# A decoder layer on eight cores: attention's projections as three rounded passes, with step orders, mask, smoothing and first loads set anew

## The chip, the cores and the metric

One Trainium2 chip, eight cores, one launch. Each core takes two of the sixteen sequences, through the whole layer; the cores exchange nothing. The metric is the device time of the slowest core, in microseconds (us).

## The reference, cut to what matters

```python
x = x + attn(_layernorm(x), W_Q, W_K, W_V, W_O, ...)       # 16 heads of 128, width 256
#   q, k, v = x W + b; rotary on q and k; masked scores, signed exp, normalised; (attn v) W_O + b_O
x = x + xattn(_layernorm(x), ctx_2048, ...)                # ctx: 1500 rows of 256 per sequence
#   ln -> quantise -> q, k, v, qx projections -> layer norm of each head -> gqa(q, k, v): "core"
#   kx, vx = ctx @ w_kv_x; layer norm of kx rows; gqa(qx, kx, vx): "xout"
#   quantise([core, xout] / proj_smooth) @ wproj
x = x + ffn(_layernorm(x), ...)                            # 16 experts, best 4, gated
```

A core holds 2 x 56 = 112 rows (`T2`) of width 256 (`C`, two halves: `KC`). The projections of attention and of cross attention are cut into chunks of 512 columns (`CH`, four heads, a "quad"): 12 chunks each (`ATTN_CHUNKS`, in the order q, k, v of each quad; `X_CHUNKS`).

## The kernel before

Five engine programs run through four phases, each with its own function: `attention_phase`, `cross_phase`, `context_phase`, `expert_phase`. There are no barriers between them; an engine goes on to the next phase's instructions when its own are issued. Within a phase the order of the steps is a list: every step has a time in units of chunks (constants such as `A_CHUNK_LAGS`, a chunk's number plus a lag), `in_order` sorts them, and each engine walks the one list and issues what is its own. SP's loads have lists of the same kind (`attention_loads`, `cross_loads`, `context_loads`). So a constant that is changed moves an instruction past others in its engine's queue, and everything queued behind it waits with it.

In the attention phase a chunk n goes: `project` (PE: x times weights, plus a bias by a one-row selection, L622) -> `copy` or `values` (ACT) -> `rotate`, `rotated` (POOL and DVE) -> `turn` (PE) -> `turn_read` (ACT). A quad then goes `score`, `mask`, `sign`, `exp`, `sum`, `weigh`, `turn_w`, `mix`, `out`, `add`. The weights of a chunk lie in `k.w[c % 4]`, are loaded by `load_weights` and are used by PE as float32 (L618).

Between these steps PE also works through 48 "key units" (L218): projections of the context's columns whose squares are summed, for the deviations of the key rows. For each four of them one load of `ctxT` is split into a rounded half (`ctx_hi`, ACT L172) and a rest (`ctx_lo`, POOL L186); the unit is then six float32r matmuls of 512 columns, an ACT square (L179) and a DVE sum (L205). 24 units lie in the attention phase (`A_UNIT_PARTS`), 24 in the cross phase (`X_UNIT_PARTS`). Their weights are centred and split first: `key_centre` (DVE L542 to L544), `key_hi` (ACT L452), `key_lo` (DVE L548), two halves.

In the cross phase a quad's scores begin with a matmul that adds the block mask (L993, float32), and `smooth` multiplies the four heads of a mixed quad by a column each, four ACT instructions (L858).

In the context phase there are 14 chunks of scores: `score` (PE L1379), `soft` (DVE L1318), `exp` (ACT L1220), `scale` (ACT L1227), `turn` (PE L1387), `hi` (ACT L1233), `lo` (DVE L1333), and `mix` with the context's rows (PE L1401). Those rows come by `load_C` into two staging buffers, and are split by `ctx_hi` (ACT L1266) and `ctx_lo` (POOL L1292); the load of p waits until the `ctx_lo` of p - 2 is done (L1175). `deviations` (L250) are broadcast loads of 128 rows for a chunk; from chunk 4 on they wait for an earlier `soft`. Towards the end the output projection's weights are loaded in 16 pieces through six buffers and split (`p_hi` ACT L1258, `p_lo` on POOL and DVE in turn, L1171); `mixture` (ACT L1246) and `out` (PE L1412) finish a group of heads.

Of the kernel before, what the change touches and what calls it, by code (L numbers as in the profile page):

```python
# [71 lines left out]
NW = 4  # L72
# [187 lines left out]
def weights_there(pe, k, c):  # L260
    pe.wait_ge(k.w_loaded[c % NW], 16 * (c // NW + 1))
# [45 lines left out]
A_VALUES = 2.05  # L307
A_CHUNK_LAGS = {"copy": 1.07, "rotate": 1.08, "rotated": 1.57, "turn": 1.85, "turn_read": 2.17}
A_HEAD_LAGS = {"score": 2.59, "mask": 3.02, "sign": 4.49, "exp": 4.66, "sum": 5.88, "weigh": 5.94, "turn_w": 5.96, "turn_w_read": 6.72, "mix": 8.34, "mix_read": 9.47, "out": 9.59, "add": 11.1}
A_UNIT_LAGS = {"k_project": -0.03, "k_square": 0.81, "k_sums": 2.52}  # L310
# [5 lines left out]
A_PART_LAGS = {"ctx_hi": -2.65, "ctx_lo": 0.1}
A_TURN_KEYS = {"keys_turn": 5.77, "keys_turn_read": 6.1}

A_WEIGHT_LEAD = 3.51
A_OUT_LOADS = (-2.86, 5.04, 11.93, 12.59)  # L320
A_PART_LOADS = (1.23, 1.85, 4.51, 8.8, 9.24, 11.75)
# [17 lines left out]
def attention_order():  # L339
# [15 lines left out]
def attention_loads():  # L355

    steps = [(c - A_WEIGHT_LEAD, "weights", c) for c in range(NW, NA + NW)]
    steps += [(time, "context", KEY_STAGES + n) for n, time in enumerate(A_PART_LOADS)]
    return in_order(steps + [(time, "out", j) for j, time in enumerate(A_OUT_LOADS)])


def attention_phase(nc, k):
    order = attention_order()
    keys = KeyUnits(k)
    with ExitStack() as ctx:
# [3 lines left out]
        def sig(name):  # L369
            return k.sig(f"a_{name}")  # L370
# [3 lines left out]
        xn, xT = sb("xn", [T2, C]), sb("xT", [128, KC, T2])  # L374
# [21 lines left out]
        normed, x_turned, x_copied = k.normed, k.x_turned, sig("x_copied")  # L396
# [20 lines left out]
        def sync(sp):  # L417
            sp.dma_start(k.x[:], k.d_x).then_inc(x_loaded, 16)
            load_weights(sp, k, 0)
            sp.wait_ge(b_zeroed, 1)  # L420
            for row in (0, LO_ROW):
                sp.dma_start(b_raw[row:row + NA, :], k.d_attn_b).then_inc(b_loaded, 16)
            sp.dma_start(wk_half(wk_raw, 0), wk_half(k.d_ctx_wk, 0)).then_inc(wk_loaded[0], 16)
            keys.load(sp, 0)
            load_weights(sp, k, 1)
            sp.dma_start(k.tables[:], k.d_tables).then_inc(tables_loaded, 16)
            sp.dma_start(wk_half(wk_raw, 1), wk_half(k.d_ctx_wk, 1)).then_inc(wk_loaded[1], 16)
            keys.load(sp, 1)
# [100 lines left out]
        def vector(dve):  # L529
# [7 lines left out]
            for step, n in order:  # L537
                if step == "key_centre":
# [1385 lines left out]
```

## Time and profile before

| | us |
|---|---|
| median of 3 runs | 420.91 |
| lowest, highest | 420.7, 447.02 |
| the profiled execution's own time | 422.29 |
| its span, on the slowest core (6) | 420.5 |
| spans of cores 0 to 7 | 417.4, 409.5, 410.6, 417.8, 419.1, 413.3, 420.5, 411.8 |
| busy on core 6: PE, DVE, ACT, POOL | 375.4, 237.1, 232.0, 144.5 |

The profiled execution is 1.8 us longer than its span and 1.4 us above the median. Its stages on core 6: attention to about 95, cross attention to 185, context to 364, experts to the end.

How to read it: PE is the matmul engine, PEld its weight load, which overlaps it; a matmul's recorded duration also overlaps that of the next, so the spacing of the starts is its cost. Of the clock that the profile calls granted, 1.00 is 2.4 GHz.

### The profile page before, as it was taken

Reading aid. Unit: us, or ns where it says so; the run is one execution under the profiler, and the core shown is the slowest. Engines: PE = TensorE matmul, PEld = TensorE weight load, DVE = VectorE, ACT = ScalarE, POOL = GpSimd, SP = SyncE. Lnnn points to the kernel's source line nnn. Section 1 sums busy time; section 2 is a strip of 40 time slices with the busy share of each in tenths; the row PEclk is TensorE's granted clock in tenths of the full one; section 3 lists DMA queues with packets and bytes.
Section 4 is the critical chain, followed back from the end, with each engine's and each line's share of the span. In section 5 each row is a group of like instructions: output and inputs, shape, how many; then the busy total and the mean of one; then the engine's idle time right before and its main releaser. Section 6 shows DMA issues by size and latency. Waiting matters only on the chain.

```text
span 420.5 us, 5764 instructions; the slowest of 8 cores (409.5 to 420.5 us)
## 1 busy us (share of the span) xinstructions
PE 375.4 (89%) x1947; PEld 299.8 (71%) x1947; DVE 237.1 (56%) x552; ACT 232.0 (55%) x466; POOL 144.5 (34%) x130
## 2 busy tenths in 40 slices
PE   3799999987999999884789999999989986589997
PEld 1366767865666766763679999998889985566775
DVE  3738565626654956622553456428034582759995
ACT  3346655535576958422766665457355573374652
POOL 2223667583535626701211011002130153355640
PEclk9999999999999999798789999999989998969999
DMA  7981540905641210016746423233650038899400
GB/s 208 263 242 60 116 159 26 274 26 83 191 153 50 101 50 1 2 46 154 176 117 200 142 79 99 48 74 100 165 181 0 26 102 239 274 320 364 137 2 11
DMA packets 21132, 53.20 MB, mean 127 GB/s; under 512 B 2816, under 2 KB 7888, under 8 KB 20976
## 3 DMA queue, kind: packets, MB, share of 16 engines
q1 hardware_dynamic: 21104, 52.84, 43.5%
q8 instruction: 16, 0.26, 0.3%
q14 instruction: 12, 0.10, 0.1%
HBM read 52.62 MB, written 0.21 MB: 126 GB/s over the span
## 4 chain that ended last, share of the span: by engine, by line
PE 70%; DMA 10%; ACT 7%; DVE 6%; POOL 3%; issue 2%; SPq 1%; DVEq 0%; ACTq 0%
PE banks L218 16%; PE banks L1401 10%; PE banks L1379 10%; PE banks L1650 6%; DMA sq<-ctx_dram 5%; PE banks L618 5%; PE banks L950 4%; PE banks L1387 4%; PE banks L1667 3%; ACT c_P L1220 2%; DMA sq<-w_dram 2%; DMA d_b_raw<-b_dram 2%; PE banks L982 2%; DMA a_b_raw<-attn_b_dram 1%; PE banks L653 1%
## 5 line engine op out<-in xcount | busy, mean ns | idle before, releaser
L1233 ACT ACTIVATE PT_hi<-banks 125x512 fp32r<-125x512 f32 x42 | 24.2, 594 | 42.1 <-PE banks L1387 42.1
L1333 DVE TENSOR_TENSOR PT_lo<-banks,PT_hi 125x512 fp32r<-125x512 f32 x42 | 28.0, 685 | 34.3 <-ACT PT_hi L1233 34.2
L1292 POOL TENSOR_TENSOR c_c_lo<-sq,c_c_hi 125x768 fp32r<-125x768 f32 x8 | 14.7, 1835 | 89.8 <-ACT c_c_hi L1266 89.8
L1401 PE MATMUL banks<-PT_hi,c_c_hi 125*128 125x256 f32 (+1 forms) x144 | 45.0, 313 | 0.2 <-issue 0.2
L1401 PE MATMUL banks<-PT_lo,c_c_hi 125*128 125x256 f32 (+1 forms) x144 | 44.0, 306 | 0.0
L1401 PE MATMUL banks<-PT_hi,c_c_lo 125*128 125x256 f32 (+1 forms) x144 | 43.9, 305 | 0.0
L179 ACT ACTIVATE sq<-banks 125x512 f32<-125x512 f32 x48 | 28.7, 598 | 23.5 <-PE banks L218 22.1
L1387 PE MATMUL banks<-ident,c_P 128*125 128x128 f32 x168 | 26.1, 289 | 13.9 <-ACT c_P L1227 10.6
L197 POOL TENSOR_TENSOR krs<-kss,mhalf 125x16 f32<-125x16 f32 x12 | 35.9, 2994 | 1.0
L1387 PEld LDWEIGHTS banks<-ident,c_P 128*125 128x125 f32 x168 | 23.7, 197 | 17.5 <-ACT c_P L1227 16.0
L1379 PE MATMUL banks<-cT_hi,q_hi 128*128 128x500 f32 x84 | 35.1, 418 | 0.6 <-ACT rows L233 0.6
L205 DVE TENSOR_REDUCE kss<-sq 125x4 f32<-125x512 f32 x48 | 31.6, 677 | 4.9 <-ACT sq L179 4.8
L1379 PE MATMUL banks<-cT_hi,q_lo 128*128 128x500 f32 x84 | 33.5, 399 | 0.0
L1379 PE MATMUL banks<-cT_lo,q_hi 128*128 128x500 f32 x84 | 33.4, 397 | 0.0
L1227 ACT ACTIVATE c_P<-c_P,c_rsum 128x500 f32<-128x500 f32 x42 | 28.5, 705 | 3.2 <-DVE c_rsum L1328 3.2
L1401 PEld LDWEIGHTS banks<-PT_hi,c_c_hi 125*128 125x128 f32 x144 | 27.7, 193 | 0.8 <-issue 0.6
L1401 PEld LDWEIGHTS banks<-PT_lo,c_c_hi 125*128 125x128 f32 x144 | 27.7, 193 | 0.3
L1401 PEld LDWEIGHTS banks<-PT_hi,c_c_lo 125*128 125x128 f32 x144 | 27.8, 193 | 0.0
L618 PE MATMUL banks<-w,a_xT 128*112 128x512 f32 x48 | 25.8, 664 | 0.5 <-ACT a_xT L449 0.4
L1318 DVE CUSTOM_DVE_ANT_0 c_P<-banks,inv_dev 128x1500 f32<-128x1500 f32 x12 | 20.6, 1719 | 9.1 <-PE banks L1379 9.1
L218 PE MATMUL banks<-wk_hi,PT_hi 128*125 128x512 f32 x48 | 22.6, 472 | 3.0 <-POOL PT_lo L186 3.0
L218 PE MATMUL banks<-wk_hi,cT_hi 128*125 128x512 f32 x48 | 20.4, 425 | 3.1 <-DVE wk_lo L548 3.1
(295 smaller groups left out, 928.9 us busy)
## 6 DMA issues: line engine op xcount, KB each, us to landing
w<-w_dram SPq DMA_DIRECT2D x24, 512.0 KB, 5.2
d_w_raw<-w_dram SPq DMA_DIRECT2D x8, 512.0 KB, 8.0
d_w<-w_dram SPq DMA_DIRECT2D x16, 256.0 KB, 8.3
stageT<-ctxT_dram SPq DMA_DIRECT2D x15, 250.0 KB, 6.2
sq<-ctx_dram SPq DMA_DIRECT2D x8, 375.0 KB
stageT<-proj_w_dram SPq DMA_DIRECT2D x9, 256.0 KB, 4.6
spare<-attn_wo_dram SPq DMA_DIRECT2D x4, 512.0 KB, 7.1
sq<-w_dram SPq DMA_DIRECT2D x4, 512.0 KB, 9.3
```

Source lines behind the costliest of these rows:

```text
L179: act.activation(k.sq[u % 4], k.p_keys[u % 2][0:TT_C], ACT.Square, scale=float(D) ** -0.5).then_inc(k.k_squared, 1)
L197: pool.tensor_tensor(out, sums, half, ALU.pow).then_inc(k.k_powed, 1)
L205: dve.tensor_reduce(out, k.sq[u % 4], AX_X, ALU.add).then_inc(k.k_summed, 1)
L218: ins = pe.matmul(k.p_keys[u % 2][0:TT_C].rearrange("p g e -> p (g e)"), x[:, kc, t0:t0 + TT_C], w[:, kc, half * CH:(half + 1) * CH], star ...
L618: pe.matmul(k.pj[n % 2], xT[:, kc, :], k.w[n % NW][:, kc, :], start=kc == 0, stop=False)
L1227: act.mul(at, at, rsum[:, i % 4:i % 4 + 1]).then_inc(scaled, 1)
L1233: act.activation(k.PT_hi[0:TT_C, SLOT_OF[i], 4 * r:4 * r + 4, :], turned_at(i, r), ACT.Copy).then_inc(PT_hi_done, 1)
L1333: dve.tensor_tensor(k.PT_lo[0:TT_C, at[0], at[1], :], turned_at(i, r), k.PT_hi[0:TT_C, at[0], at[1], :].bitcast(F32), ALU.subtract).then_i ...
L1379: ins = pe.matmul(scores(i)[:, t, :], x[:, kc, b, m * QR:(m + 1) * QR], c[:, kc, :], start=n == 0, stop=n == len(terms) - 1)
L1387: ins = pe.transpose(turned_at(i, r)[:, a, :], P[i % 2][:, j * TT_C:(j + 1) * TT_C], k.ident[:])
L1401: ins = pe.matmul(mixed_at(n, kc), c[:, j, kc * 128:(kc + 1) * 128], p[0:TT_C, slots(n), j, :], start=j == 0 and t == 0, stop=j == NT_C - ...
L1650: pe.matmul(ph[e % NPH][:], x[:, kc, :], w[e % R1][:, kc, :], start=n == 0, stop=False)
```

## The change

1. **Attention's projections.** Instead of float32 matmuls on the weights as loaded, weights and activations are each split into a float32r rounding and a float32r rest, and three products are added: x_hi w_hi, x_lo w_hi, x_hi w_lo, two halves each, so six matmuls. New per chunk: an ACT copy of 128x1024 (`weights_hi`) and a DVE subtraction of 128x1024 (`weights_lo`), whose result takes the place of the loaded weights in `k.w`. The rounded halves lie in three places of `q_lo`. PE waits for `w_hi_done` before a projection's first matmul and for `w_lo_done` before its fifth. x gets one more DVE instruction, once.
2. **Mask.** The identity and block mask of L993 are copied to float32r once (two small ACT copies), and the matmul uses those.
3. **Smoothing** in the cross phase: one DVE multiplication of the quad, reading PSUM, in place of the four ACT instructions.
4. **First loads** are now steps of `attention_loads` and have times: `ctxT` stages 1, 2 and 3 come earlier, the weights of chunks 1 to 3 and the tables later.
5. **Step orders** of all three phases are set anew: 18 units lie in the part of attention beside the projections, where 14 did, 6 behind it, where 10 did; in the context phase both first context loads go ahead of the deviations of chunk 2 and both their splits ahead of the first `exp`; the second sequence's context loads and splits come one to two chunks earlier; the projection's loads come earlier and its splits later.

```diff
+def weights_hi(act, k, c):
+    weights_there(act, k, c)
+    wait(act, k.projected, c - 2)
+    act.activation(k.w_hi(c), k.w[c % NW][:], ACT.Copy).then_inc(k.w_hi_done, 1)
+
+def weights_lo(dve, k, c):
+    dve.wait_ge(k.w_hi_done, c + 1)
+    dve.tensor_tensor(k.w_lo[c % NW][:], k.w[c % NW][:], k.w_hi(c).bitcast(F32), ALU.subtract).then_inc(k.w_lo_done, 1)
...
-A_UNIT_PARTS = ((14, 0.69, 12.12), (10, 12.4, 16.17))
+A_SPLITS = ((12, -0.87, 11.88),)
+A_SPLIT_LAG = 0.44
+A_UNIT_PARTS = ((18, 0.73, 11.53), (6, 11.79, 15.35))
...
-                    weights_there(pe, k, n)
+                    pe.wait_ge(k.w_hi_done, n + 1)
...
-                        pe.matmul(k.pj[n % 2], xT[:, kc, :], k.w[n % NW][:, kc, :], start=kc == 0, stop=False)
+                        pe.matmul(k.pj[n % 2], x_hi[:, kc, :], k.w_hi(n)[:, kc, :], start=kc == 0, stop=False)
+                    if n == 0:
+                        pe.wait_ge(x_lo_done, 1)
+                    for kc in range(KC):
+                        pe.matmul(k.pj[n % 2], x_lo[:, kc, :], k.w_hi(n)[:, kc, :], start=False, stop=False)
+                    pe.wait_ge(k.w_lo_done, n + 1)
+                    for kc in range(KC):
+                        pe.matmul(k.pj[n % 2], x_hi[:, kc, :], k.w_lo[n % NW][:, kc, :], start=False, stop=False)
...
-                    pe.matmul(k.ps, k.ident[0:T2, 0:T2], k.tables[:, T_BLOCK:T_BLOCK + T2].unsqueeze(1).to_broadcast([T2, HC, T2]),
-                              start=True, stop=False)
+                    if n == 0:
+                        pe.wait_ge(block_done, 1)
+                    pe.matmul(k.ps, ident_r[:], block_r[:].unsqueeze(1).to_broadcast([T2, HC, T2]), start=True, stop=False)
...
-                        ins = act.mul(y[n % 2][:, h, :], k.pz[:, h, :], k.rsm[:, HC * n + h:HC * n + h + 1])
+                    dve.tensor_tensor(y[n % 2][:], k.pz, k.rsm[:, HC * n:HC * (n + 1)].unsqueeze(2).to_broadcast([128, HC, T2]),
+                                      ALU.mult).then_inc(smoothed, 1)
...
-C_CONTEXT = (0.7, 2.08, 2.37, 3.85, 9.53, 10.46, 10.83, 11.35)
+C_CONTEXT = (-1.61, -1.05, 2.53, 4.15, 7.98, 9.91, 10.43, 10.87)
-C_SPLIT = ((4, 13.55, 14.8), (10, 15.12, 16.39), (2, 18.26, 18.58))
+C_SPLIT = ((4, 14.07, 14.59), (10, 14.82, 16.94), (2, 18.91, 23.41))
-C_CONTEXT_LOADS = (-0.04, -0.04, 0.44, 2.0, 3.42, 3.85, 9.53, 10.27)
+C_CONTEXT_LOADS = (-0.62, -0.51, 1.69, 1.95, 3.16, 6.71, 8.01, 9.03)
-C_PROJECT_LOADS = ((6, 9.33, 12.34), (10, 14.86, 17.34))
+C_PROJECT_LOADS = ((6, 6.33, 11.59), (10, 11.5, 17.85))
```

## Rows read from the trace of the kernel before

**Rows 1.** The page, part 1: busy us (share) xinstructions of each engine

```profile
PE 375.4 (89%) x1947; PEld 299.8 (71%) x1947; DVE 237.1 (56%) x552; ACT 232.0 (55%) x466; POOL 144.5 (34%) x130
```

**Rows 2.** Busy time by stretch, core 6; last three: granted clock, DMA share, GB/s

```profile
core 6: us, PE busy (x) PEld busy (x) DVE busy (x) ACT busy (x) POOL busy (x), PEclk, DMA share, GB/s
...
20.50:67.50 47.00, 47.00 (x216) 31.85 (x215) 27.80 (x54) 25.48 (x53) 23.91 (x23) 1.00 0.49 136
67.50:95.90 28.40, 25.90 (x137) 20.85 (x135) 13.76 (x29) 14.46 (x31) 18.81 (x14) 1.00 0.37 111
...
110.00:167.00 57.00, 57.00 (x263) 38.58 (x261) 36.31 (x143) 40.14 (x118) 27.39 (x31) 1.00 0.24 81
...
185.00:198.30 13.30, 8.37 (x36) 6.70 (x36) 2.16 (x4) 0.72 (x1) 0.00 (x0) 0.97 0.62 145
198.30:223.00 24.70, 19.57 (x94) 16.52 (x95) 11.87 (x23) 16.88 (x28) 5.45 (x3) 0.81 0.58 140
...
346.00:370.00 24.00, 13.79 (x97) 12.95 (x96) 12.98 (x24) 9.45 (x16) 8.49 (x9) 0.89 0.82 247
```

**Rows 3.** Chain of waits: start us, us, what; pieces of matmuls

```profile
44.80 1.72 PE banks L618 x4
46.75 1.40 PE banks L218 x6
```

**Rows 4.** Timeline of PE at a quad's scores, cross phase: start us, us

```profile
124.30 0.92 PE L993 MATMUL banks<-tables,ident 112*112 112x448 f32 x2
125.05 0.95 PE L996 MATMUL banks<-kTs,qT 128*112 128x112 f32 x8
```

**Rows 5.** Timeline of the kernel's start, several engines: start us, us

```profile
7.52 3.75 PE L618 MATMUL banks<-w,a_xT 128*112 128x512 f32 x4 [0.45 <-ACT a_xT L449]
...
10.26 2.08 DVE L544 TENSOR_TENSOR spare<-spare,a_w_mean 128x1024 f32<-128x1024 f32 x1
...
12.37 1.06 ACT L452 ACTIVATE wk_hi<-spare 128x1024 fp32r<-128x1024 f32 x1 [2.35 <-DVE spare L544]
...
13.46 1.23 DVE L548 TENSOR_TENSOR wk_lo<-spare,wk_hi 128x1024 fp32r<-128x1024 f32 x1 [1.12 <-ACT wk_hi L452]
...
14.83 0.76 PE L218 MATMUL banks<-wk_hi,cT_hi 128*125 128x512 f32 x1 [3.13 <-DVE wk_lo L548]
```

**Rows 6.** Timeline of ACT, cross phase: the smoothing of one quad

```profile
161.47 1.08 ACT L858 ACTIVATE b_y<-banks,rsm 128x112 bf16<-128x112 f32 x4
```

**Rows 7.** Timeline of DVE and ACT at the context phase's start

```profile
191.63 0.21 DVE L1324 TENSOR_SCALAR c_ebias<-qb,c_mx 128x1 f32<-128x1 f32 x1
...
197.58 0.84 ACT L1266 ACTIVATE c_c_hi<-sq 125x768 fp32r<-125x768 f32 x1 [12.66 <-DMA sq<-ctx_dram]
...
203.43 1.71 DVE L1318 CUSTOM_DVE_ANT_0 c_P<-banks,spare 128x1500 f32<-128x1500 f32 x1
...
206.77 1.54 ACT L1220 ACTIVATE c_P<-c_P,c_ebias 128x1500 f32<-128x1500 f32 x1
```

**Rows 8.** Chain of waits: the two context loads that it holds (issue, us to landing)

```profile
186.28 11.19 DMA sq<-ctx_dram
...
294.30 9.39 DMA sq<-ctx_dram
```

**Rows 9.** Busy time by stretch, while the context loads alone are in flight

```profile
196.00:200.00 4.00, 0.00 (x0) 0.00 (x0) 0.02 (x1) 2.37 (x3) 1.41 (x1) 0.70 0.32 126
```

**Rows 10.** Timelines of ACT and PE behind the second of these loads

```profile
303.71 0.84 ACT L1266 ACTIVATE c_c_hi<-sq 125x768 fp32r<-125x768 f32 x1 [6.53 <-DMA sq<-ctx_dram]
...
305.91 0.67 PE L1387 MATMUL banks<-ident,c_P 128*125 128x128 f32 x4 [2.05 <-DVE PT_lo L1333]
```

**Rows 11.** Chain of waits: eighteen matmuls of 384 columns, twice

```profile
306.60 4.95 PE banks L1401 x18
...
312.93 3.17 PE banks L1401 x18
```

**Rows 12.** Timeline of PE before the last group's output

```profile
354.57 2.90 PE L1412 MATMUL banks<-c_UT,c_wv 128*128 128x112 f32 x12 [4.10 <-ACT c_UT L1246]
```

More of the change, by code:

```diff
@@ L302, in in_order @@
     return [(name, n) for time, name, n in sorted(steps, key=lambda step: step[0])]
[L307 to L310, printed above, removed]
-A_UNIT_PARTS = ((14, 0.69, 12.12), (10, 12.4, 16.17))
-A_POWER_LAG = 4.96
-A_CONTEXT = {"key_centre": (-5.22, -0.67), "key_hi": (-1.0, 1.09), "key_lo": (-1.69, 1.94)}
-A_SCALES = 6.4
[L316 to L321, printed above, removed]
+A_VALUES = 2.14
+A_CHUNK_LAGS = {"copy": 0.41, "rotate": 1.42, "rotated": 1.73, "turn": 1.73, "turn_read": 2.27}
+A_SPLITS = ((12, -0.87, 11.88),)
+A_SPLIT_LAG = 0.44
+A_HEAD_LAGS = {"score": 2.25, "mask": 3.28, "sign": 4.39, "exp": 4.74, "sum": 5.27, "weigh": 5.6, "turn_w": 5.35, "turn_w_read": 6.88, "mix": 8.02, "mix_read": 9.17, "out": 9.58, "add": 11.18}
+A_UNIT_LAGS = {"k_project": -0.08, "k_square": 0.96, "k_sums": 2.7}
+A_UNIT_PARTS = ((18, 0.73, 11.53), (6, 11.79, 15.35))
+A_POWER_LAG = 5.12
+A_CONTEXT = {"key_centre": (-8.72, -0.28), "key_hi": (-0.95, 1.3), "key_lo": (-2.97, 1.92)}
+A_SCALES = 6.4
+A_PART_LAGS = {"ctx_hi": -3.84, "ctx_lo": -0.1}
+A_TURN_KEYS = {"keys_turn": 5.51, "keys_turn_read": 6.31}
+A_FIRST_LOADS = {"x": -9.42, "biases": -7.62, "tables": -3.7, "vectors": -2.48, "out_bias": -1.7}
+A_FIRST_WEIGHTS = (-9.19, -3.76, -3.07, -1.97)
+A_KEY_LOADS = (-6.37, -3.65)
+A_WEIGHT_LEAD = 4.49
+A_OUT_LOADS = (-1.65, 6.6, 13.59, 18.35)
+A_PART_LOADS = (-6.0, -4.52, -3.51, -2.6, 0.11, 4.21, 7.94, 11.26, 13.43)
 def spread(*parts):
@@ L344, in attention_order @@
         steps += [(times[UNITS_N * n] + lag, name, n) for name, lag in A_PART_LAGS.items()]
+    for c, at in enumerate(spread(*A_SPLITS)):
+        steps += [(at, "weights_hi", c), (at + A_SPLIT_LAG, "weights_lo", c)]
     for i in range(HC):
@@ L355, in attention_loads @@
 def attention_loads():
-    steps = [(c - A_WEIGHT_LEAD, "weights", c) for c in range(NW, NA + NW)]
-    steps += [(time, "context", KEY_STAGES + n) for n, time in enumerate(A_PART_LOADS)]
-    return in_order(steps + [(time, "out", j) for j, time in enumerate(A_OUT_LOADS)])
+    steps = [(time, name, 0) for name, time in A_FIRST_LOADS.items()]
+    steps += [(c - A_WEIGHT_LEAD, "weights", c) for c in range(NW, NA + NW)]
+    for name, times in (("weights", A_FIRST_WEIGHTS), ("keys", A_KEY_LOADS), ("context", A_PART_LOADS), ("out", A_OUT_LOADS)):
+        steps += [(time, name, n) for n, time in enumerate(times)]
+    return in_order(steps)
 def attention_phase(nc, k):
@@ L448, in scalar @@
                     act.wait_ge(x_turned, 1)
-                    act.activation(xT[:], k.tp[:, 0:KC, :], ACT.Copy).then_inc(x_copied, 1)
+                    act.activation(x_hi[:], k.tp[:, 0:KC, :], ACT.Copy).then_inc(x_hi_done, 1)
+                if step == "weights_hi":
+                    weights_hi(act, k, n)
                 if step == "key_hi":
@@ L545, in vector @@
                                       ALU.subtract).then_inc(wk_centred, 1)
+                if step == "weights_lo":
+                    weights_lo(dve, k, n)
                 if step == "key_lo":
```

125 lines of the change are left out of this document (67 added, 58 removed).

## The prediction

> **What bounds the kernel now.** I read the page's busy times first: PE is busy for 375 us of 420.5, no other engine for more than 57% [rows 1]. So where PE has no gap, only PE's own work counts, and where it has one, the question is who ends it. Busy time by stretch separates the two [rows 2]. From 20.5 to 67.5 (attention's projections) and from 110 to 167 (most of the cross phase) PE has no gap, with DVE, ACT and POOL at 60%, 50 to 70% and 50%. The gaps lie elsewhere: some 3 us before the first key unit, 2.5 between 67.5 and 95.9, 5 between 185 and 198.3, another 5 up to 223 at a granted clock of 0.81, and 10 between 346 and 370. The chain of waits then names what ends them, and two of its pieces are loads of context rows, 11.19 and 9.39 us from issue to landing [rows 8].
>
> **The change, part by part.** The sum is made against the profiled execution's own 422.3 us (span 420.5 plus 1.8), which is 1.4 above the median of the runs shown.
>
> *Projections on PE.* Four recorded float32 matmuls of a chunk take 1.72 us, six float32r matmuls of the same 512 columns 1.40 [rows 3]. The new projection is six of the latter: 0.32 saved. PE is without a gap over chunks 2 to 11, and chunk 1 nearly so, so eleven of them count: **-3.5**. The bias matmul is as it was.
>
> *What feeds them.* ACT gets a 128x1024 copy per chunk (1.06, as L452), DVE a 128x1024 subtraction (1.23, as L548) [rows 5], and between 20.5 and 67.5 there are ten of each. Four more key units lie there, with a square and a sum each, about 0.6 and 0.7 by the same 512 columns. DVE goes from 27.8 to 27.8 + 12.3 + 2.7 = 42.8 us, ACT from 25.5 to 25.5 + 10.6 + 2.4 = 38.5. PE's stretch becomes 47 - 3.2 + 4 x 1.40 = 49.4. Both stay below it, at 87% and 78%, but they are queues in a fixed order: behind `weights_lo` on DVE stand the cosine product, the sums and the mask, for which POOL, ACT and in the end PE wait. In the new order three or four PE steps (some 4 us) lie between two projections, and `copy`, `weights_hi` and `weights_lo` (0.6 + 1.06 + 1.23 = 2.9) fit behind the one and ahead of the other, with about 1 us left where a context split stands between them. The cover is thin, so I take **+2.5** for waits that PE will show here, between 0 and 11 (1 us per chunk). The engines' relief afterwards (six fewer sums and squares behind the projections, where PE waits 2.5 us) is taken at nothing: fewer units there also mean less to fill the chain of the last quads. Its bound from below is -2.5.
>
> *The start.* Now the first projection runs at 7.5, before the key weights are there, in time that PE would idle anyway; at the pace of PE's first matmuls, about half the later one, four take 3.75 us [rows 5]. In the new order it cannot: on ACT `weights_hi` 0 stands behind `key_hi` 0 (12.37 + 1.06 = 13.4) and ends at 14.5; on DVE `weights_lo` 0 stands behind `key_lo` 0 (14.7) and ends at 15.9. Two of the six matmuls and the bias then remain, at that pace about 1.7, so the first unit starts at 17.6 instead of 14.83, 2.8 late. The projection of chunk 1 has its weights by then: `key_centre` 1 (1.2 + 0.2 + 1.2) and `weights_lo` 1 end at 19.8. If PE reaches its full pace no later than now, part of the 2.8 comes back. **+2.5**, between 1.5 and 4. The loads' new order costs nothing in this sum: the context's first stage keeps its place, and the key weights of the second half, behind 250 KB more, are wanted only at 15.9.
>
> *Mask.* The two float32 matmuls of L993 take 125.05 - 124.30 = 0.75 [rows 4]; one float32r matmul of 448 columns is 0.20, by 1.40 / 6 for 512 [rows 3]. Four quads, PE without a gap: **-2.2**. The two copies are hidden, since `block_done` is wanted some twenty steps later.
>
> *Smoothing.* ACT loses 1.08 per quad [rows 6], DVE gains about 0.6. Neither is the bound between 110 and 167, PE is: nothing, within 1 either way.
>
> *Context, start.* `soft` 0 is ready at 191.84, but ACT's queue holds `ctx_hi` 0 ahead of `exp` 0, and its load landed at 197.5; `exp` 0 then began at 198.3 [rows 7]. The load had gone out behind 750 KB of deviations. Now both context loads go first, at 185.5 and 185.8, but both splits stand ahead of `exp` 0. With only such loads in flight the DMA engines are 0.32 busy and move 126 GB/s [rows 9]: 375 KB takes 3.0 us, two take 6.1. With some 2 us until data moves, the second lands at 193.7, and `exp` 0 starts about 195.0 instead of 198.3: -3.3. Chunk 1 gains again: `soft` 1 stood behind `lo` (0,0) and began 5.1 us after `exp` 0, and `ctx_hi` 1 stood ahead of `exp` 1; now `soft` 1 follows `sum` 0. ACT's own work between the two exponentials (1.7 + 0.2 + 3 x 0.65 + 3 x 0.5, about 1 of waits) is 6.4, against 8.4 now: -2. I take **-5**. The bounds: if the second load takes the 9.39 us of the other row, `exp` 0 starts at 196, and nothing comes on top: -2.3; if it lands with the first, at once after `soft` 0, -5.8 and 2 more: -7.8. Next late is then the load of part 2, behind the deviations of chunk 3.
>
> The Trainium skill's page "DMA: Bandwidth & Descriptors", section "Why a DMA increments its semaphore by 16 and not by 1", says that a DMA is split over the largest number of engines up to 16 that divides its outermost dimension. A context load has 125 partitions, which makes 5 of 16, and the 0.32 agrees. Were the same loads split over all 16, at 126 / 0.32 = 394 GB/s, both would land in about 1.9 us, `exp` 0 would follow `soft` 0 at once, and the sum would be 3.1 us lower.
>
> *Context, middle.* `ctx_hi` 6 held ACT's queue for 6.53 us, and with it `hi` (10,0); PE idled 2.05 and then ran its next eighteen matmuls in 4.95 instead of 3.17 [rows 10, 11]. The load was issued at 294.3, after the deviations of chunk 12. In the new list load 6 follows those of chunk 10 and load 7 those of chunk 11, two chunks and one chunk earlier, and each wait that they keep (`ctx_lo` 4 and 5) is done earlier too. Load 7, which takes over load 6's place in front of `hi` (10,0), goes out about 8 us before the old issue and is wanted about 11 us after its own; it lands after 9.4. **-3.8**, between 0 and that.
>
> *Context, end.* `mixture` 5 stands on ACT behind `p_hi` 13, which waits for loads, which wait for `p_lo` of six before; PE idled 4.10 for it [rows 12]. Now `p_hi` starts 4 to 5 us later, but six pieces lie ready, and DVE no longer has `quantise` 4 between its `p_lo`. By 0.6 per `p_hi`, 1.3 per `p_lo` on POOL and 4 us per load I get `p_hi` 13 at about 350 to 351 instead of 354, and the experts' first weights, issued behind the last piece, 1.5 earlier. Against it `mix` (4,3) now stands directly ahead of `out` 4, with `mixture` 4 between (0.9). **-1.5**, between -4 and +1.
>
> Sum: -3.5 + 2.5 + 2.5 - 2.2 - 5 - 3.8 - 1.5 = -11.0. 422.3 - 11.0 = 411.3, or as a median of such runs 409.9: **410**.
>
> **Rivals.** *The splits starve PE.* Each `weights_lo` has to be done 0.9 us after its projection starts, on a DVE that is 87% full. For it: DVE's 128x1024 product beside a POOL split took 2.08 instead of 1.23 [rows 5], and POOL is half busy. With ten at 2.08 DVE has 27.8 + 20.8 + 2.7 = 51.3 us to do in PE's 49.4, and DVE is the bound. Against it: DVE's order leaves each split a place of its own. The place is PE's wait ahead of the fifth matmul; from 1 us per chunk on, the 13.5 us that the other terms bring are gone but for 2.5, and from 1.25 the kernel is slower. At 2 us per chunk (+22 instead of +2.5): 429.5. The Trainium skill's "GPSIMD Engine Reference", section "Key points", states the contention for DVE instructions with two SBUF inputs; `weights_lo` is one, and the 2.08 agrees.
>
> *Context gains stay away.* If landing times, not places in the queue, set the start (-2.3), the earlier loads only meet the deviations elsewhere (middle 0), and the end stays: 410 + 2.7 + 3.8 + 1.5 = 418, within 2%. For it: of the 6.53 us that ACT waited in the middle PE showed only 3.8, and a landing of 11 us would leave load 7 no slack [rows 8, 10].
>
> *The three passes save nothing* and the waits are 6: 410 + 3.5 + 3.5 = 417.
>
> **How the numbers follow.** My forecast 0.55. Starved PE 0.2, half of it mild (near 418), half at or beyond the old time, 0.1 of that over 2% slower. Context gains away 0.15, passes without gain 0.1. Faster by over 2% means below 412.5, slower above 429.3; 2% is about what a measurement of this kernel can tell. Some of the forecast's own spread lies above 412.5 and some of the rivals' below: 0.55 faster, 0.33 same, 0.12 slower. The range goes from 402 (context start and end at their best bounds, 5.3 below the sum, and the supply at nothing, 2.5) to 421, which takes in the two mild rivals and leaves out the starved one. The likeliest case alone: 405 to 415.
>
> **What would show it.** Right: L618's successor spaced 0.23 per matmul; first unit near 17.6; PE without gaps over 1 us from 21 to 70; `exp` 0 about 10 us after the last query step, not 14; no wait of ACT on a context load near `hi` (10,0); `mixture` 5 within 2 us of its `mix`. Wrong: PE gaps ended by `w_lo` at most chunks, DVE over 90% busy in attention, ACT still waiting over 5 us for a context load.

## The result, and the profile after

| | before | after |
|---|---|---|
| median of 4 runs of each, in turn on one chip, us | 422.11 | 416.29 |
| lowest, highest of after | | 415.99, 419.23 |
| the profiled execution's own time | 422.3 | 416.31 |
| its span, on the slowest core | 420.5 (core 6) | 414.4 (core 7) |

The ratio is 0.9883, 95% interval 0.9851 to 0.9915: faster by 1.2%, less than the 2% line, where 2.6% was forecast. In some executions a part of the cores shows a lower granted clock and the time is some per cent longer; the ratios leave these out, and the trace of `ctx112_again` below, which is one of them, is read on cores 4 to 7 alone. The page, part 1, of the kernel after:

```profile
PE 361.0 (87%) x1967; PEld 296.5 (72%) x1967; DVE 254.6 (61%) x569; ACT 239.5 (58%) x464; POOL 151.9 (37%) x130
```

PE has 14 us less to do than in [rows 1], but the span fell by 6 only. Busy time by stretch, core 7, in the stretches of [rows 2] (the last is moved by 3 us with the kernel):

```profile
20.50:67.50 47.00, 43.61 (x216) 34.22 (x215) 37.54 (x57) 31.57 (x58) 24.56 (x21) 0.96 0.48 139
67.50:95.90 28.40, 27.54 (x153) 22.61 (x152) 19.61 (x35) 16.03 (x35) 21.57 (x17) 1.00 0.32 102
110.00:167.00 57.00, 55.58 (x257) 38.36 (x256) 39.32 (x148) 38.39 (x108) 27.48 (x30) 1.00 0.37 104
185.00:198.30 13.30, 8.40 (x36) 6.70 (x36) 2.16 (x4) 0.84 (x1) 1.80 (x1) 0.97 0.83 170
198.30:223.00 24.70, 18.11 (x93) 15.03 (x94) 11.74 (x23) 16.73 (x26) 3.65 (x2) 0.81 0.53 142
343.00:367.00 24.00, 15.02 (x106) 13.53 (x105) 12.61 (x29) 11.55 (x18) 11.68 (x11) 0.81 0.92 289
```

PE now has 3.4 us of gaps beside the projections and 1.4 in the cross phase, where it had none, the granted clock beside the projections is 0.96 for 1.00, and the two stretches at the context's start, 185 to 223, hold 26.5 us of PE's work where they held 27.9: the gap that the forecast wanted smaller is larger. To see each term by itself, the table takes from each core's trace the first or last start of a few lines, and gives the median over the eight cores of the time between them. "Query rows" is the last of ACT's copies that make the context phase's deviation rows (L233); it is the last thing before the context phase that the context's start needs.

| us | before | after | change | forecast |
|---|---|---|---|---|
| start to first key unit (L218) | 15.2 | 17.7 | +2.5 | +2.5 |
| to the bias matmul of attention's last projection (L622, L656) | 51.8 | 59.2 | +7.3 | +4.6 (four units more, 5.6; -3.5; +2.5) |
| to the cross phase's first projection | 41.3 | 35.1 | -6.2 | -5.6 (four units fewer) |
| to the last query rows | 73.8 | 71.4 | -2.3 | -2.2 |
| to `exp` 0 | 13.1 | 16.3 | **+3.2** | **-3.3** |
| `exp` 0 to the last `exp` | 133.2 | 127.3 | -5.9 | -5.8 |
| to the last add of the experts | 82.4 | 82.2 | -0.2 | -1.5 |
| query rows to the end | 229.1 | 226.1 | -3.0 | -10.3 |

(Medians of single stretches do not add up exactly; the median core's last add came at 412.6 before and 409.0 after, the slowest core's at 417.7 and 411.7. The median core's last query rows came at 182.8 in both.)

Five units more, not four, start ahead of the last projection in the new order, 18 where 13 did, and one unit fewer starts behind the cross phase's first projection, 16 where 17 did. Counted so, the forecast for the second row was +6.0.

The slowest core sets the time, and its terms are not those of the median. From core 6 before to core 7 after, the last query rows stay at 184.6, the stretch to `exp` 0 grows by 2.8 us, that to the last `exp` shrinks by 8.7, and the rest by 0.1: the 6.0 us that the kernel gained.

The timelines of ACT and PE of the kernel after, core 7, at the context's start, and the load in the chain of waits:

```profile
194.44 0.84 ACT L1303 ACTIVATE c_c_hi<-sq 125x768 fp32r<-125x768 f32 x1 [9.55 <-DMA sq<-ctx_dram]
200.36 0.84 ACT L1303 ACTIVATE c_c_hi<-sq 125x768 fp32r<-125x768 f32 x1 [5.08 <-DMA sq<-ctx_dram]
201.11 1.53 ACT L1257 ACTIVATE c_P<-c_P,c_ebias 128x1500 f32<-128x1500 f32 x1
```

```profile
203.73 1.22 PE L1424 MATMUL banks<-ident,c_P 128*125 128x128 f32 x4 [10.19 <-ACT c_P L1264]
```

```profile
185.73 14.61 DMA sq<-ctx_dram
```

Here is where the gain went. `soft` 0 is done as early as before (`ebias` at 191.63 in both profiled cores), the two context loads are issued first, at 185.4 and 185.7, and they land 9 and 14.6 us later. Both splits (L1303) stand ahead of `exp` 0 on ACT, so `exp` 0 waits for the later of the two and PE waits 10.19 us. Busy time by stretch between the first landing and the second has the DMA engines 0.99 busy, at 200 GB/s:

```profile
194.40:200.40 6.00, 0.00 (x0) 0.00 (x0) 0.00 (x0) 0.88 (x2) 1.80 (x1) 0.76 0.99 200
```

SP's timeline shows what flies with them:

```profile
185.41 0.74 SPq L1213 DMA_DIRECT2D sq<-ctx_dram  x2
186.19 1.88 SPq L250 DMA_DIRECT2D inv_dev<-deviation_rows  x2
188.11 1.00 SPq L1216 DMA_DIRECT2D stageT<-ctxT_dram  x2
189.16 1.12 SPq L250 DMA_DIRECT2D inv_dev<-deviation_rows  x2
190.32 0.75 SPq L1216 DMA_DIRECT2D stageT<-ctxT_dram  x1
191.12 3.51 SPq L1216 DMA_DIRECT2D c_stage<-ctxT_dram  x1
197.27 6.12 SPq L1213 DMA_DIRECT2D sq<-ctx_dram  x2
```

In the middle PE's gap behind `ctx_hi` 6 is gone. Busy time by stretch, first the kernel before (core 6), then after (core 7):

```profile
297.00:311.00 14.00, 11.94 (x59) 11.15 (x58) 4.12 (x8) 6.54 (x11) 3.65 (x2) 0.88 0.63 180
```

```profile
297.00:311.00 14.00, 14.00 (x80) 13.18 (x79) 5.97 (x13) 6.18 (x10) 1.83 (x1) 1.00 0.51 133
```

### The profile page after: what moved, and what is told of

Read it like the earlier page. It is cut to its first block, busy times and chain, and to the rows that moved or that the text cites. A ratio compares the mean times of both kernels' runs of the same rounds, so it can differ in the third digit from the quotient of the medians.

```text
span 414.2 us, 5830 instructions; the slowest of 8 cores (407.8 to 414.4 us)
## 1 busy us (share of the span) xinstructions
PE 361.0 (87%) x1967; PEld 296.5 (72%) x1967; DVE 254.6 (61%) x569; ACT 239.5 (58%) x464; POOL 151.9 (37%) x130
## 4 chain that ended last, share of the span: by engine, by line
PE 66%; DMA 9%; DVE 9%; ACT 7%; POOL 3%; issue 2%; SPq 2%; DVEq 0%; ACTq 0%
PE banks L218 13%; PE banks L1438 11%; PE banks L1416 11%; PE banks L1687 6%; PE banks L1424 4%; PE banks L986 4%; DMA sq<-ctx_dram 4%; PE banks L1704 3%; DMA spare<-ctx_wk_dram 3%; ACT c_P L1257 2%; PE banks L687 2%; DMA d_b_raw<-b_dram 2%; DMA sq<-w_dram 2%; PE banks L645 1%; PE banks L649 1%
## 5 line engine op out<-in xcount | busy, mean ns | idle before, releaser
L1424 PE MATMUL banks<-ident,c_P 128*125 128x128 f32 x168 | 25.1, 281 | 13.4 <-ACT c_P L1264 12.4
L1416 PE MATMUL banks<-cT_hi,q_hi 128*128 128x500 f32 x84 | 35.1, 418 | 0.6 <-ACT rows L233 0.6
L1424 PEld LDWEIGHTS banks<-ident,c_P 128*125 128x125 f32 x168 | 23.1, 191 | 17.1 <-ACT c_P L1264 15.2
L179 ACT ACTIVATE sq<-banks 125x512 f32<-125x512 f32 x48 | 28.7, 599 | 10.2 <-PE banks L218 9.4
L1257 ACT ACTIVATE c_P<-c_P,c_ebias 128x1500 f32<-128x1500 f32 x14 | 21.7, 1548 | 7.6 <-DVE c_ebias L1361 7.6
L986 PE MATMUL banks<-w,b_xq 128*112 128x512 f32 x48 | 22.6, 594 | 0.3 <-ACT b_xq L840 0.3
L218 PE MATMUL banks<-wk_hi,PT_hi 128*125 128x512 f32 x48 | 22.1, 461 | 0.6 <-ACT sq L179 0.4
```

The lines of the kernel that those rows point to most:

```text
L179: act.activation(k.sq[u % 4], k.p_keys[u % 2][0:TT_C], ACT.Square, scale=float(D) ** -0.5).then_inc(k.k_squared, 1)
L218: ins = pe.matmul(k.p_keys[u % 2][0:TT_C].rearrange("p g e -> p (g e)"), x[:, kc, t0:t0 + TT_C], w[:, kc, half * CH:(half + 1) * CH], star ...
L986: ins = pe.matmul(k.pj[n % 2], xq[:, X_SOURCE[kind], kc, :], k.w[(NA + n) % NW][:, kc, :], start=kc == 0, stop=kc == KC - 1)
L1257: act.activation(P[i % 2][:], P[i % 2][:], ACT.Exp, scale=SCALE, bias=ebias[:, i % 2:i % 2 + 1], accum_out=esum[:, i % 4:i % 4 + 1]).then_ ...
L1416: ins = pe.matmul(scores(i)[:, t, :], x[:, kc, b, m * QR:(m + 1) * QR], c[:, kc, :], start=n == 0, stop=n == len(terms) - 1)
L1424: ins = pe.transpose(turned_at(i, r)[:, a, :], P[i % 2][:, j * TT_C:(j + 1) * TT_C], k.ident[:])
```

## The experiments

Ratios are to the kernel before, run beside each; the changed kernel itself has 0.9883. "To `exp` 0", "middle" and "rest" are the rows of the table above from the query rows on (medians over the cores, us). They come from one profiled execution of each kernel. The ratios of `hi_late`, `one_ahead`, `alone` and `again_behind` cannot be told from that of the changed kernel: for these the columns show where time goes, not a gain of the whole.

| kernel | ratio (95%) | to `exp` 0 | middle | query rows to end |
|---|---|---|---|---|
| before | 1 | 13.1 | 133.2 | 229.1 |
| after | 0.9883 (0.9851 to 0.9915) | 16.3 | 127.3 | 226.1 |
| old_context | 0.9971 (0.9933 to 1.0009) | 13.8 | 134.1 | 229.1 |
| hi_late | 0.9877 (0.9832 to 0.9922) | 7.4 | 137.8 | 227.3 |
| one_ahead | 0.9856 (0.9726 to 0.9986) | 10.1 | 131.2 | 223.7 |
| alone | 0.9871 (0.9824 to 0.9919) | 11.0 | 132.8 | 226.2 |
| again_behind | 0.9847 (0.9764 to 0.993) | 14.9 | 127.5 | 224.6 |
| behind_dev | 0.9953 (0.9919 to 0.9987) | 18.2 | 127.7 | 227.6 |
| ctx16 | 0.9664 (0.9598 to 0.9731) | 9.0 | 127.7 | 218.9 |
| ctx112_again (cores 4 to 7) | 0.9699 (0.9633 to 0.9766) | 9.4 | 126.8 | 218.7 |
| ctx115 | 0.9837 (0.9803 to 0.9871) | 13.6 | 127.2 | 224.1 |
| late16 | 0.9707 (0.9667 to 0.9747) | 7.4 | 127.7 | 216.6 |
| one_ahead16 | 0.9703 (0.9616 to 0.9791) | 7.5 | 128.4 | 217.4 |
| before16 | 0.9831 (0.9793 to 0.9869) | 10.2 | 130.6 | 223.3 |

My theory after the result: the context's start failed because of the landing of the first two loads, and all else is as forecast. The rivals: the gain is eaten in attention; the place of the splits on ACT alone does it; something later takes the gain back whatever the start does.

### The context's order undone: old_context

All constants of the context phase (`C_...`) from the kernel before, the rest of the change kept.

> The new kernel with every constant of the context phase (steps and loads) as in the kernel before. It takes that part of the change away. By the milestones of the two traces (medians of the cores, from the last step of the cross phase to the end: 229.8 us before, 226.2 after) it should be 3 to 4 us slower than the new kernel, ratio about 0.996 to 0.998. By my prediction of 10 us for this part it would be 10 us slower, ratio 1.01.

0.9971: the projections, mask, smoothing and loads are together worth 0.3%, with no change at all inside the interval, and the context's order the other 0.9%, some 3.7 us of the 10.3 forecast for it. So the shortfall is in the context phase.

### The splits late: hi_late

```diff
-C_CONTEXT = (-1.61, -1.05, 2.53,
+C_CONTEXT = (1.9, 2.42, 2.53,
```

> The new kernel with the first two context splits moved on ACT behind the first chunk's exponential, scales and roundings (times 1.9 and 2.42 in place of -1.61 and -1.05); the loads keep their places. Theory (the late start of exp 0 is only ACT's queue held by a load that nobody else needs yet): exp 0 starts within 1 us of soft 0's end, 8 to 9 us sooner than now after the last step of the cross phase, and 5 to 8 us of it reach the total: ratio to the kernel before 0.970 to 0.976. Rival (the deviations' loads or the copy of the rounding of chunk 1 end last anyway): exp 0 sooner, but exp 2 and the total unchanged within 1 us, ratio 0.988.

`exp` 0 follows `soft` 0 at once, 9 us sooner than in the changed kernel, and the end is 1.2 later: the middle takes 10.5 us more. The 5 to 8 us of the theory did not come, and the rival's ratio (0.988) did, though what is late is neither of the two things that it named. The timelines of ACT and PE, core 3:

```profile
214.81 0.84 ACT L1303 ACTIVATE c_c_hi<-sq 125x768 fp32r<-125x768 f32 x1 [8.48 <-DMA sq<-ctx_dram]
```

```profile
218.65 2.07 PE L1424 MATMUL banks<-ident,c_P 128*125 128x128 f32 x8 [8.42 <-ACT c_P L1264]
```

The load of part 2 waits for `ctx_lo` 0, which waits for the late `ctx_hi` 0; it went out at 202.69 and took 12.10 us, and ACT waited for it. The stall is moved by one load. The splits' place on ACT alone is not the cause.

### One split ahead of exp 0, one behind: one_ahead

```diff
-C_CONTEXT = (-1.61, -1.05, 2.53,
+C_CONTEXT = (-1.61, 1.4, 2.53,
```

> The changed kernel with the second split of context rows behind exp 0, the first still ahead of it; SP's order is as it was. Theory (both landings were missed by the forecast, and exp 0 pays for the second one with its wait of 5.08 us and its own 0.84): exp 0 begins about 6 us sooner, at 195 for 201, ctx_lo 0 and with it the third load are not late, so that unlike with both splits late most of it stays: 3 to 5 us, ratio 0.977 to 0.981. Rival (the next thing late is the deviations or the third load, and takes it back): ratio 0.985 to 0.99.

`exp` 0 comes 6.2 us sooner, as expected; 2.4 of it reach the end, where 3 to 5 were expected. The chain of waits, core 2, names the third load next:

```profile
186.35 8.08 DMA sq<-ctx_dram
...
197.38 16.25 DMA sq<-ctx_dram
```

So even an `exp` 0 that comes early is worth only a part while each of these loads takes 8 to 16 us.

### Nothing behind the two loads: alone

```diff
                     load_C(n)
+                    if n == 1:
+                        sp.wait_ge(c_loaded[0], 16)
+                        sp.wait_ge(c_loaded[1], 16)
```

> The new kernel, but SP waits for the landing of the first two context loads before it issues anything behind them. It measures the landing of these two with nothing behind. If they run on 5 engines and only their own bytes count: the first about 5 us after issue, the second about 8, exp 0 near 194.5. If landing is as now (9 and 14.6), what is issued behind them doesn't matter. The deviations of chunk 2 are then 8 us later, and soft 2 may wait for them.

With no other load issued behind them, the second lands 9.50 us after its issue, for 14.61. `exp` 0 is 5.3 us sooner, but the middle is 5.5 longer and the end does not move: the deviations, the keys and the third context load are now issued together from 197.0 on, the third load takes 12.86 us, and ACT waits 3.07 for it. The expectation had the second landing at about 8 us, 1.5 too soon, and said nothing of the third load. The loads in the chain of waits, core 0:

```profile
187.45 9.50 DMA sq<-ctx_dram
...
201.51 12.86 DMA sq<-ctx_dram
```

While the two fly alone, busy time by stretch has the DMA engines at 0.26 and 98 GB/s, where [rows 9] had 0.32 and 126:

```profile
189.00:197.00 8.00, 6.23 (x28) 4.88 (x26) 2.15 (x4) 0.87 (x2) 1.80 (x1) 1.00 0.26 98
```

### What flies beside them: again_behind and behind_dev

```diff
-C_AGAIN_LOADS = (0.69, 0.77, 1.29, 1.55, 2.07, 3.0)
+C_AGAIN_LOADS = (1.70, 1.71, 1.72, 1.73, 2.07, 3.0)
```

> The changed kernel with its first four key loads for the second batch (4 x 250 KB, issued from 188.1 to 191.2, right behind the first deviations) moved behind the third context load. Theory (the bytes that now follow the two context loads are what stretches the second to 14.6 us): it lands some 4 us sooner, near the 9.5 us that both took with nothing behind them, exp 0 comes 4 us sooner, and since the key loads are wanted only much later the end gains 3 to 4 us, ratio to the kernel before 0.98. Rival (a load of 125 rows is slow in its own right, and the deviations alone fill the rest): exp 0 moves by less than 1.5 us, ratio 0.985 to 0.99 as the changed kernel.

The second load takes 13.13 us on the slowest core in place of 14.61 (by the median of the cores 12.8 for 14.0), `exp` 0 comes 1.4 us sooner, and the end with it. The rival was nearer: the four key loads account for some 1.4 us of the 5 us between 9.5 and 14.6. That the rest is with the deviations is what `alone` leaves for them; no run took them away by themselves.

```diff
-C_CONTEXT_LOADS = (-0.62, -0.51,
+C_CONTEXT_LOADS = (0.02, 0.03,
```

> The changed kernel with its first two context loads issued behind the deviations of chunk 2 (375 KB) instead of ahead of them, all else as it is. The forecast's theory (a place at the head of the queue brings the landing forward): both land 1 to 2 us later and the end with them, ratio to the kernel before 0.991 to 0.993. Rival (the place of 0.8 us in the queue of issues decides nothing, since all of them share the DMA engines while they fly): within 0.7 us of the changed kernel, or even sooner because the deviations of chunk 2 land earlier.

Put behind the deviations of chunk 2 (two transfers, 750 KB together; the expectation counts one of them), the loads hold `exp` 0 up by 1.9 us more and the end by 1.5: the forecast's idea of the queue's head is right, and the rival falls. It is worth 1.9 us, and the second split, which the new order puts ahead of `exp` 0 too, costs more than that: without it, in one_ahead, `exp` 0 begins 6.2 us sooner.

### The same bytes over more DMA engines: ctx16, before16, ctx115

```diff
-sp.dma_start(k.stageC[p % 2], k.d_ctx[p // NPC, :, ...]).then_inc(c_loaded[p % 2], 16)
+for rows in (slice(0, 112), slice(112, TT_C)):
+    sp.dma_start(k.stageC[p % 2][rows], k.d_ctx[p // NPC, rows, ...]).then_inc(c_loaded[p % 2], 16)
```

(and 32 for 16 where `c_loaded` is waited for.)

> The new kernel with each context load of 125 rows issued as two, of 112 and of 13 rows; order and splits as in the new kernel. Theory A (a load of 125 rows runs on 5 of 16 DMA engines and that sets its landing): the first two land 4 to 6 us after issue instead of 9 and 14.6, exp 0 starts at about 192 instead of 201 on the slowest core, total 5 to 8 us less, ratio 0.970 to 0.976. Theory B (what is issued behind them shares the engines, so landing follows the bytes in flight): the second still lands 10 us or more after issue, total within 2 us of the new kernel.

> The kernel before, with each load of context rows made in two transfers, of 112 and 13 rows, and nothing else. Theory (a load of 125 rows is slow in itself, wherever it stands in the queue): both of the loads on the old chain shrink. The first landed 11.19 us after its issue, the seventh 9.39; cut by a third as in the changed kernel, exp 0 comes some 4 us sooner and ACT's wait of 6.53 us in the middle halves, so PE's 3.8 us there go: 6 to 9 us in all, a ratio to the kernel before of 0.98 to 0.985. Rival (what delays them is the deviations ahead of them and around them): less than 2 us, ratio 0.995 or more.

The edit takes 7.2 us off the changed kernel, all of it between the query rows and `exp` 0, and 5.8 off the kernel before: 2.9 ahead of `exp` 0, 2.6 in the middle. Rest of the order kept, loads quick: the new order is then worth 229.1 - 218.9 = 10.2 us together with them, and 4.4 more than the old order with the same loads. Whether it is the engines or the second transfer that helps is told by a division that changes only the sizes:

```diff
-for rows in (slice(0, 112), slice(112, TT_C)):
+for rows in (slice(0, 115), slice(115, TT_C)):
```

> The changed kernel with each load of context rows in two transfers of 115 and 10 rows, in place of 112 and 13. Theory (the number of DMA engines that a transfer is spread over decides, and by the rule of the largest divisor up to 16 the 115 rows still use 5, as 125 did): exp 0 begins 15 us or more after the last query rows, as in the changed kernel, and the ratio to the kernel before is 0.985 to 0.99. Rival (it is two transfers in place of one, whatever their size, that are quicker): as with 112 and 13, exp 0 after 8 us, ratio 0.967 to 0.972.

> The 112 + 13 rows once more, beside the other division of the same rows. By either theory 0.967 to 0.971.

The chain rows of `ctx115`, core 3, and of `ctx16`, core 7:

```profile
185.65 11.03 DMA sq<-ctx_dram
```

```profile
187.16 5.20 DMA sq<-ctx_dram
```

Each row begins at the issue of the small transfer of the second load. From the issue of the large one, 0.4 us earlier in the one and 1.1 in the other, the load takes 11.4 and 6.3 us; the medians over the cores are 10.8 and 6.3, with 125 rows in one transfer 14.0.

115 + 10 rows: `exp` 0 after 13.6 us, the end 2.0 us earlier than with 125. 112 + 13: 9.0 and 9.4 in the two traces, and 7.2 and 7.4 earlier. So some 2 of the 7 us come with there being two transfers, and 5 with how the rows divide; the theory of `ctx115` had 15 us or more and a ratio from 0.985, and was near but did not allow for the 2. That fits the rule of the Trainium skill, "DMA: Bandwidth & Descriptors", section "Why a DMA increments its semaphore by 16 and not by 1": the largest divisor up to 16 of the outermost size is 16 for 112, 13 for 13, but 5 for 115 as for 125. The traces agree: while one load of context rows lands, the semaphore that it counts up gets 5 updates with 125 rows, 15 (5 + 10) with 115 + 10, and 29 (16 + 13) with 112 + 13, where a load of 128 rows, as that of `c_wv`, gets 16.

### Both edits: late16 and one_ahead16

> The changed kernel with both edits at once: the first two splits of context rows behind exp 0 and exp 1, and each load as 112 + 13 rows. Theory (the landing decides, the place of the split only while the landing is late): no better than the split loads alone, 411 to 413; exp 0 comes under 1 us sooner, and nothing follows from it. Rival (the place on ACT is worth something of its own once the loads are quick): exp 0 follows soft 0 at once and the later parts no longer hold ACT, 408 to 410. Third: the late splits free their buffers late, the loads of parts 2 and 3 go out late, and as in the run with late splits alone 2 or more us are given back: 414 to 416.

> One split of context rows ahead of exp 0 and one behind, with each load as 112 + 13 rows. Theory (of the split loads' gain most is in the landing; one split ahead keeps the third load early and takes 1 to 2 us of wait from exp 0): 1 us faster than with both late or both early, 407 to 410, ratio 0.965 to 0.97. Rival (once the loads are quick the order on ACT is worth nothing): the same as the other two, ratio 0.967 to 0.971.

The three orders on ACT give 0.9664 and 0.9699, 0.9707, 0.9703: the same within their intervals, as late16's first theory and one_ahead16's rival had it, though `exp` 0 came 1.6 us sooner in late16 where that theory had under 1, and its 408.7 us lie in the range of the rival (the kernel before was 2.8 us quicker beside it than beside `ctx16`). By the time from the query rows to the end the late ones lead by 1.5 to 2.3 us, which their medians do not show. In late16 the split that waited 8.48 us in hi_late waits for nothing; busy time by stretch from 8 us behind the query rows, first after (core 7), then late16 (core 4):

```profile
192.60:212.60 20.00, 9.31 (x41) 7.42 (x40) 5.48 (x10) 9.77 (x15) 3.60 (x2) 0.74 0.60 149
```

```profile
194.40:214.40 20.00, 16.41 (x94) 13.20 (x93) 11.79 (x23) 16.45 (x26) 5.49 (x3) 1.00 0.78 182
```

7 us more of PE's work in 20, and the granted clock stays at 1.00 (2.4 GHz), where it fell to 0.74 with PE idle. All four are faster than both kernels.

### The terms outside the context: no_split and mask32

no_split leaves out DVE's subtraction of the weights; the third pass reads the rounded weights again, so that the low part of the weights is missing from the result and PE's work is the same.

```diff
-                if step == "weights_lo":
-                    weights_lo(dve, k, n)
...
-                    pe.wait_ge(k.w_lo_done, n + 1)
-                        pe.matmul(k.pj[n % 2], x_hi[:, kc, :], k.w_lo[n % NW][:, kc, :], ...)
+                        pe.matmul(k.pj[n % 2], x_hi[:, kc, :], k.w_hi(n)[:, kc, :], ...)
```

> The changed kernel without DVE's twelve subtractions weights_lo in attention; the third pass of each projection reads the rounded weights again, so PE's work is the same (the low part of the weights is left out of the result). Theory (PE's gaps of about 3.4 us between 20 and 67.5 come from what feeds it, and the first unit waits partly for weights_lo 0): attention ends 3 to 4 us sooner, the start included, ratio to the changed kernel about 0.99. Rival (PE's pace of 49.4 us for the stretch holds it, and the gaps come from the four more key units): under 1 us.

0.978 (0.9749 to 0.981), which is 0.990 of the changed kernel, as its theory had it. The stretch from the first key unit to the bias of the last projection is 56.2 us for 59.2, the first unit 0.5 sooner: 3.5 us hang on these subtractions. What PE waits for when they are there, two timelines of the kernel after, core 7:

```profile
23.26 1.84 DVE L599 TENSOR_TENSOR tok<-tok,spare 112x512 f32<-112x512 f32 x1 [0.71 <-POOL spare L543]
```

```profile
25.15 0.61 PE L662 MATMUL banks<-ident,tok 112*128 112x112 f32 x4 [1.48 <-DVE tok L599]
```

mask32 has the mask's matmul in float32 again (ident and tables for ident_r and block_r).

> The changed kernel with the mask's matmuls of the cross phase in float32 as before; the two copies stay. Theory (PE has no gap there, four quads at 0.55 us): the cross phase takes 2.2 us longer, as the prediction has it. Rival (another engine's order sets the pace of the quads): under 0.7 us.

0.9958 (0.9929 to 0.9986), and from the first cross projection to the last 57.6 us for 56.0, 1.0 more behind it: 2.6 in all, by the medians. From the start of the projection's last recorded matmuls to that of the quad's scores a quad takes 2.04 us, in the changed kernel 1.49: the 0.55 of the sum. The timeline of PE in mask32, core 1, then after, core 7:

```profile
127.52 1.45 PE L986 MATMUL banks<-w,b_xq 128*112 128x512 f32 x3
128.81 0.92 PE L1031 MATMUL banks<-tables,ident 112*112 112x448 f32 x2
129.56 0.95 PE L1034 MATMUL banks<-kTs,qT 128*112 128x112 f32 x8
```

```profile
126.63 1.45 PE L986 MATMUL banks<-w,b_xq 128*112 128x512 f32 x3
127.51 0.77 PE L1031 MATMUL banks<-b_block_r,b_ident_r 112*112 112x448 f32 x1
128.12 0.95 PE L1033 MATMUL banks<-kTs,qT 128*112 128x112 f32 x8
```

## Why the prediction was wrong, by its own steps

*Projections, -3.5: right.* In the timeline of PE the six matmuls of a projection start at 37.96 and the bias at 39.36: 1.40.

```profile
37.96 0.62 PE L645 MATMUL banks<-q_lo,a_x_hi 128*112 128x512 f32 x2
38.42 0.63 PE L649 MATMUL banks<-q_lo,a_x_lo 128*112 128x512 f32 x2
38.89 0.63 PE L652 MATMUL banks<-w_lo,a_x_hi 128*112 128x512 f32 x2
39.36 0.40 PE L656 MATMUL banks<-q_lo,q_hi 112*112 112x512 f32 x1
```

*What feeds them, +2.5: right in kind, 1.3 too small.* The stretch grew by 7.3, where five units (7.0) and the projections (-3.5) make 3.5, so the waits are 3.8, of which no_split gives 3.0 back. The sum had four units; the fifth, 1.4 us, is one that the cross phase has less. They are not the same at every chunk; the largest lies at the first two, where `tok` of chunk 0 is late (the rows under no_split). Starved PE, at 0.2, did not come: DVE was 80% busy in the stretch, and its subtraction took 1.27 us on average, not 2.08 (groups of instructions of DVE, core 7, 20.5 to 67.5: busy us, mean ns, idle before and its releaser):

```profile
L274 DVE TENSOR_TENSOR w_lo<-w,q_lo 128x1024 fp32r<-128x1024 f32 x8 | 10.2, 1269 | 6.5 <-ACT q_lo L268 6.5
```

It waited for ACT's rounding more than PE waited for it.

On cores 4, 6 and 7 the waits for chunk 0 cost more than their own length: behind PE's gaps of 1.48 and 0.57 us (before 25.15 and 26.33 on core 7) the granted clock falls to 1.2 GHz for a while, and the matmuls of 512 columns start 0.42 us apart instead of 0.23. Cores 0, 1 and 5 have gaps of the same size there and keep 2.4 GHz. Busy time by stretch, core 7:

```profile
26.50:31.00 4.50, 4.50 (x14) 3.34 (x14) 3.73 (x4) 1.87 (x3) 0.76 (x1) 0.62 0.56 161
```

At 0.62 these 4.5 us hold 1.7 us less of work than at 1.00, by this row. The stretch to the bias is 59.8 to 60.0 us on these three cores, and 57.1 to 59.3 on the others.

*The start, +2.5: right* by the median, 17.7 for 17.6; the cores lie between 15.3 and 19.2.

*Mask, -2.2, and smoothing, 0: right in the sum, in part by luck.* The mask's share is 0.55 a quad, 2.2 in all, and mask32 costs 2.6. But one key unit fewer starts in the cross phase, 1.4, and PE, which was to have no gap there, has 1.4 us of them between 110 and 167, the longest 0.73 behind ACT's `aT` (L890). The two cancel in the 2.3 that the table shows.

*Context, start, -5: wrong, and this is what made the prediction wrong.* The step that failed is "375 KB takes 3.0 us, two take 6.1. With some 2 us until data moves, the second lands at 193.7, and `exp` 0 starts about 195.0 instead of 198.3: -3.3." The second landed at 200.3 and `exp` 0 began at 201.1; over the cores the term is +3.2. Two things were wrong in it. First, 126 GB/s came from a stretch in which such loads flew alone, and was laid on one in which 1,500 KB of deviations (two chunks) and 1,000 KB of keys are issued within 6 us behind them. Alone, the second takes 9.5 us, 1.3 more than the forecast; with them 14.6. Second, the bound from below (-2.3) used a load of 9.39 us [rows 8] that had less beside it: 750 KB of deviations ahead of it, and 512 KB of weights and one context load issued within 2.4 us behind it, with the DMA engines 0.72 busy until it landed, for 0.89 while the second load of the new kernel flew. So it was no bound. Why these loads are so slow at all is in `ctx16` and `ctx115`: each goes over 5 of 16 DMA engines, which the text named, and spread over more they land in less than half the time (6.3 us for 14.0). The other half of the step, -2 for chunk 1, came: it is in the middle row of the table.

The experiments add what the step did not ask: what is late next. It said "the load of part 2, behind the deviations of chunk 3", but priced that at nothing. hi_late and one_ahead show its price, 8.4 and 4.5 us of PE's time. So had `exp` 0 come at 195 with loads as slow as they are, only some 2.4 of 6.2 us would have been kept, by one_ahead.

*Context, middle, -3.8: right for the stretch that it names.* PE has no gap from 297 to 311, and ACT's wait for the context load near `hi` (10,0) is 0.86 us for 6.53. From `exp` 0 to the last `exp` the median is -5.9, where this and chunk 1 make -5.8, but that they agree is in part luck: cores 1, 2, 4 and 7 had no such gap before and gained some 5 us all the same, where chunk 1 makes 2, and on the slowest cores it is -8.7. What gives the other 3 us is not shown.

*Context, end, -1.5: wrong by its size.* PE no longer waits for `mixture` 5, where it idled 4.10 [rows 12]: it goes from the projection's matmuls to the group's output at 347.66 without a gap. But the experts begin no earlier. The chain of waits runs by another way, first the kernel before (core 6), then after (core 7):

```profile
350.28 7.03 DMA sq<-w_dram
357.34 1.07 ACT q_hi L127
...
361.91 6.60 DMA d_b_raw<-b_dram
369.70 2.90 PE banks L1650 x6
```

```profile
344.23 6.58 DMA sq<-w_dram
350.83 1.07 ACT q_hi L127
...
355.53 6.95 DMA d_b_raw<-b_dram
363.67 2.90 PE banks L1687 x6
```

From the issue of the experts' first weights to their first matmuls it is 19.4 us in both, and the issue comes 17.5 us after the last `exp` began before and 17.3 after, on these cores; the forecast had 1.5 of gain there. What was removed was a wait beside this chain, not on it.

*The rivals and the signs.* Of the signs of being wrong that the text names, one came: ACT waits over 5 us for a context load, twice (9.55 and 5.08). "Context gains stay away" (418) came nearest in size and half in mechanism: landing times set the start. But the middle's gain came, which it denied. For loads spread over all 16 DMA engines the text had `exp` 0 at once behind `soft` 0 and 3.1 us less than its own sum; with 112 + 13 rows `exp` 0 stands 1.6 us behind that (9.0 for 7.4), and the gain over the 125 rows is 7.2, since the 125 rows are slower than it had them.

On the slowest cores, then, where the single terms make -11.3 (the context's start by its parts, -3.3 and -2) and -6.0 came: 0.7 lost up to the query rows, 6.1 at `exp` 0 and 1.4 behind the last `exp`, and 2.9 won in the middle beyond the forecast. The loss at `exp` 0 alone makes -4.9 of the -11.0, above the 2% line; without the unforeseen gain in the middle the kernel would have come nearer still to the old time.

## What to carry to other kernels

Price a load that an in-order engine waits for by its landing among everything issued in the next ten microseconds, not by its bytes over a rate read while it flew alone; here that is 14.6 us against 8.2. Before a consumer is moved ahead of critical work in an engine's queue, ask for the later of the landings that it needs, and for the next load that its buffer frees. And look at the outer size of a slow load: 125 rows as 112 + 13 was worth more (1.7 to 2.2%) than the whole change (1.2%), in the old order and in the new.

## What was not expected of the hardware

One load of 375 KB took from 3.8 us (late16, core 4, the third load as two transfers) to 16.25 us (one_ahead, the third load as one), on the same queue. The chain row of late16, core 4, which begins at the issue of the small transfer, 0.4 us behind the large one:

```profile
203.15 3.40 DMA sq<-ctx_dram
```

And two transfers in place of one helped by 2 us even where the large one kept 115 of the 125 rows; why is open, and wasn't tried further.
